# Interleaving the second attention's first projections with the expert units of a two-layer transformer kernel, and a new order at the start of the expert stage

## Chip, cores and metric

The kernel runs on one core of a Trainium2 chip. The metric is the device time of one execution in microseconds, lower is better. The engines are PE (TensorE, matrix products), DVE (VectorE), ACT (ScalarE), POOL (GpSimd) and SP (SyncE, which here only issues DMAs). Each takes its instructions in program order; semaphores tie them together.

## What is computed

Two pre-norm layers run on 4 sequences of 512 tokens with 256 features, in float32. In this cut, `ln` is a layer norm.

```python
x = x + attention0(ln(x))   # 16 heads of 128, 8 kv heads, window 128, rms norm, rope
x = x + moe(ln(x))          # 16 experts, top 6, inner 176, plus a shared MLP, inner 352
x = x + attention1(ln(x))   # 16 heads of 16, full softmax, bias bo
x = x + mlp(ln(x))          # ternary weights, dff 1024, exact gelu

# moe: probs = softmax(xf @ gate_w.T); weights, chosen = top_k(probs, 6)
#      out = sum_e combine[t, e] * (silu(g_e) * u_e) @ w2_e.T + shared(xf)
```

## The kernel before

The kernel is one block of hand-ordered code for each engine. No scheduler reorders it: what stands first in an engine's code runs first there. Each float32 product is made of float32r halves (high and low), so PE transposes a tile into PSUM, ACT keeps the high part in SBUF, and DVE subtracts it from the PSUM value for the low part. This chain of three is called keep and split below.

**The expert stage** (here "the units") is a loop over k = 0 to 157. Units 0 to 31 are the shared MLP, two for each of the 16 token tiles. Units 32 to 157 are the 126 places, each 128 gathered token rows of one expert: 63 for token group 0 (sequences 0 and 1) and 63 for group 1. In iteration k PE does `gate_up(k)`, six products, reads the expert number of the next unit, then `turn_act(k - 1)` (two transposes of the gated activation), `turn_row` of the row tile for unit k + 2, and `down(k - 2)`, five products. ACT and DVE have loops of the same k.

**Ahead of the units** `turn_row`, `keep_row` and `split_row` prepare the first eight token tiles in PSUM banks 0 and 1, so tile q waits for the split of tile q - 2 (`wait(pe, row_split, q - 1)`), and `logits` computes the router. DVE's `route` (parts 0 to 4) and `place_tokens` (parts 5 to 8) turn the logits into `index` (which place each token's row goes to); `ROUTE_AT` says in which iteration each part stands, `RANKS_AT` where PE counts the ranks. POOL normalizes the tokens (`rstd(i)` then `rows_apply(i)` for sequence i, after DVE's `norm_stats(i, i)`), computes the low parts of four experts' weights (`low_weights`), and then scatters: `scatter(g)` sends the rows of group g to DRAM in 48 indirect DMAs. ACT's `high_weights(n)` makes the high part of expert weights, and waits for the low part of the one two before it.

**SP** loads the row tile of place j (`load_rows(j)`, a ring of 3, 136 KB) and stores the result of place j - 8 (`store_y`, a ring of 4, 128 KB) in one loop. The first `load_rows` of a group waits for all 48 scatters of it.

**Into the second attention.** `gather(b)` on POOL adds the expert results back to the residual of sequence b in 24 indirect DMAs; gather(0) begins when group 0's results are stored. Then `low_heads` (low parts of the attention weights), `rstd`, `norm_apply` of sequence 0, which `first_heads` on PE transposes from iteration `TURN1_AT` = 145. `project_tile` makes a q or k tile (four of them, `split_tile` is their keep and split), `project_values` the two value halves. SP's `keep_copies` writes q and k to DRAM six times 256 KB for each of two tiles, and `stack_pair` reads one pair of heads back (two times 256 KB). `pair_step` is the attention loop: 8 head pairs of 8 steps for each sequence. In step n = 4 of sequence 0, DVE computes the norm statistics of sequence 1, POOL applies them, and PE turns the result in step (5, 2). Before that POOL has a queue: `memset` of `v1` and `nm1`, then 16 of the 48 gathers of sequences 2 and 3 (`gather_some(16)`), which wait for the last stored result of group 1.

## Time and profile before

| | us |
|---|---|
| median of 3 runs | 1392.24 |
| lowest and highest | 1388.25, 1394.64 |
| the profiled execution | 1393.14 |
| its span in the profile | 1391.4 |

| engine | busy us | share |
|---|---|---|
| PE | 1261.1 | 91% |
| DVE | 1057.4 | 76% |
| ACT | 800.8 | 58% |
| POOL | 769.3 | 55% |

The profile gives each engine's busy time in 40 equal slices of 34.8 us, the clock that PE was granted in them (1.2 or 2.4 GHz, or a mean of both), and rows in order of time. A row has the start, the duration, the engine, the line, the operation with the tiles it writes and reads, and in brackets how long the engine had been idle and what ended that. A row with x4 merges four instructions. "issue" is a wait that the profile ascribes to nothing.

### The profile page before, as it was taken

Reading aid. Unit: us, or ns where it says so; the run is one execution under the profiler, and the core shown is the slowest. Engines: PE = TensorE matmul, PEld = TensorE weight load, DVE = VectorE, ACT = ScalarE, POOL = GpSimd, SP = SyncE. Lnnn points to the kernel's source line nnn. Section 1 sums busy time; section 2 is a strip of 40 time slices with the busy share of each in tenths; the row PEclk is TensorE's granted clock in tenths of the full one; section 3 lists DMA queues with packets and bytes.
Section 4 is the critical chain, followed back from the end, with each engine's and each line's share of the span. In section 5 each row is a group of like instructions: output and inputs, shape, how many; then the busy total and the mean of one; then the engine's idle time right before and its main releaser. Section 6 shows DMA issues by size and latency. Waiting matters only on the chain.

```text
span 1391.4 us, 27615 instructions
## 1 busy us (share of the span) xinstructions
PE 1261.1 (91%) x7958; PEld 1017.3 (73%) x7958; DVE 1057.4 (76%) x3034; ACT 800.8 (58%) x2273; POOL 769.3 (55%) x906
## 2 busy tenths in 40 slices
PE   4799999999999999968699999999577689999898
PEld 3588988998899889768688899999333244444477
DVE  6889999999999999868567666666364557788455
ACT  3765566556555655546455666665144466766655
POOL 5766666665676566767606605882617574324121
PEclk9999999999999999969999999999766899999999
DMA  5299710000000000343236748993734665332001
GB/s 180 79 343 282 226 48 2 1 2 1 1 1 1 1 2 1 110 180 137 105 92 208 231 133 201 199 201 114 175 94 99 144 151 144 118 117 66 0 20 42
DMA packets 98930, 148.00 MB, mean 106 GB/s; under 512 B 10244, under 2 KB 76164, under 8 KB 98308
## 3 DMA queue, kind: packets, MB, share of 16 engines
q1 hardware_dynamic: 79604, 118.02, 26.8%
q0 software_dynamic: 19184, 28.23, 9.9%
q8 instruction: 72, 1.18, 0.4%
q14 instruction: 70, 0.57, 0.1%
HBM read 101.81 MB, written 75.15 MB: 127 GB/s over the span
## 4 chain that ended last, share of the span: by engine, by line
PE 45%; POOL 18%; DVE 14%; issue 7%; DMA 4%; ACT 3%; SPq 1%; DVEq 0%; POOLq 0%; ACTq 0%
POOL x_res L672 6%; PE ps L2021 4%; POOL xs L662 4%; PE ps L2060 3%; PE ps L1689 3%; PE ps L1776 3%; PE ps L1691 3%; PE ps L1690 3%; PE ps L1732 3%; POOL rope L604 2%; PE ps L2156 2%; DVE ssum L975 2%; POOL rms L602 2%; PE ps L2179 2%; DVE qkn L964 2%
## 5 line engine op out<-in xcount | busy, mean ns | idle before, releaser
L1252 DVE TENSOR_REDUCE nm<-ps 128x1 f32<-128x512 f32 x256 | 166.1, 684 | 101.8 <-PE ps L2021 101.2
L672 POOL DMA_INDIRECT x_res<-ys,index x96 | 149.0, 1552 | 86.7 <-DMA ys<-y_out 52.4
L1609 ACT ACTIVATE pT<-ps 128x512 f32<-128x512 f32 x256 | 143.2, 598 | 89.9 <-PE ps L2034 88.4
L2021 PE MATMUL ps<-kst,qst 64*128 64x512 f32 x256 | 108.9, 503 | 32.4 <-DMA kst<-copies 30.9
L1073 DVE SCALAR_TENSOR_TENSOR act_in<-ps,w_col,sg 128x176 f32<-128x176 f32 x252 | 72.5, 329 | 85.4 <-ACT sg L1516 85.0
L1689 PE MATMUL ps<-wqkv_lo,xnT_hi 128*128 128x512 f32 x256 | 126.4, 494 | 8.3 <-DVE xnT_lo L878 3.0
L604 POOL TENSOR_TENSOR rope<-rope 128x384 f32<-128x384 f32 x128 | 132.7, 1037 | 0.0
L2021 PEld LDWEIGHTS ps<-kst,qst 64*128 64x128 f32 x256 | 45.8, 206 | 104.8 <-DVE nm L1252 43.3
L1776 PE MATMUL ps<-qkT 128*128 128x128 f32 x896 | 121.6, 276 | 0.1
L600 POOL TENSOR_TENSOR msq<-ssum,eps_sum 128x3 f32<-128x3 f32 x128 | 25.2, 197 | 171.1 <-DVE ssum L975 171.1
L2034 PE MATMUL ps<-qsm,kst 64*128 64x512 f32 x256 | 113.1, 499 | 5.3 <-ACT pT L1609 4.8
L602 POOL TENSOR_TENSOR rms<-msq,minus_half 128x3 f32<-128x3 f32 x128 | 110.5, 863 | 10.0
L1431 ACT ACTIVATE rope<-ps 128x384 f32<-128x384 f32 x128 | 62.8, 491 | 84.4 <-PE ps L1691 84.0
L1776 PEld LDWEIGHTS ps<-qkT 128*128 128x128 f32 x896 | 110.6, 192 | 0.9 <-issue 0.4
L1416 ACT ACTIVATE probT<-ps 128x256 f32<-128x256 f32 x128 | 49.3, 385 | 106.7 <-PE ps L1805 80.7
L662 POOL DMA_INDIRECT xs<-late_rows,index x72 | 73.4, 1019 | 65.4 <-DVE index L1170 43.8
L1464 ACT ACTIVATE yT<-ps,nmax 128x128 f32<-128x128 f32 x256 | 92.6, 375 | 25.8 <-DVE nmax L955 25.5
L1516 ACT ACTIVATE sg<-ps 128x176 f32<-128x176 f32 x158 | 50.2, 318 | 93.7 <-PE ps L1864 92.1
L939 DVE TENSOR_TENSOR yT<-yT,rsums 128x256 f32<-128x256 f32 x112 | 102.2, 912 | 2.6
L1691 PE MATMUL ps<-wqkv_hi,xnT_hi 128*128 128x512 f32 x256 | 102.9, 402 | 0.0
L1690 PE MATMUL ps<-wqkv_hi,xnT_lo 128*128 128x512 f32 x256 | 102.4, 400 | 0.0
L1732 PE MATMUL ps<-parted,v 128*128 128x256 f32 x384 | 99.3, 381 | 2.0 <-POOL parted L590 1.6
(283 smaller groups left out, 4186.4 us busy)
## 6 DMA issues: line engine op xcount, KB each, us to landing
xs<-in_c_zero SPq DMA_DIRECT2D x2, 8568.0 KB, 82.3
yT<-xs SPq DMA_DIRECT2D x126, 136.0 KB
ys<-y_out SPq DMA_DIRECT2D x126, 128.0 KB
w_raw<-in_wexp SPq DMA_DIRECT2D x1, 10944.0 KB, 37.1
wex<-w_raw SPq DMA_DIRECT2D x16, 608.0 KB, 7.4
copies<-qk_hi SPq DMA_DIRECT2D x32, 256.0 KB
qst<-copies SPq DMA_DIRECT2D x32, 256.0 KB, 2.6
kst<-copies SPq DMA_DIRECT2D x32, 256.0 KB, 3.0
```

The costliest lines, as they stand in the source:

```text
L602: nc.gpsimd.tensor_tensor(rms[:, s, :], msq[:, s, :], minus_half[:, 0:3], ALU.pow).then_inc(rms_ready, 1)
L604: nc.gpsimd.tensor_tensor(rope1[:, s, :], rope1[:, s, :], rope2[:, s, :], ALU.add).then_inc(rotated, 1)
L662: nc.gpsimd.indirect_dma_start(out=x_rows[g][:, :], out_offset=bass.IndirectOffsetOnAxis(ap=index[:, t, e:e + 1], axis=0), in_=rows_in(t), ...
L672: nc.gpsimd.indirect_dma_start(out=x_res[:, t, :], out_offset=None, in_=y_rows[GROUP_OF[b]][:, :], in_offset=bass.IndirectOffsetOnAxis(ap= ...
L1252: V.tensor_reduce(nm1[:, n % 2, t, col:col + 1], ps[:, 1 + s1_slot(p), :], AX.X, ALU.max, negate=True).then_inc(s1_max, 1)
L1609: A(pT1[:, u % 2, 2 * (m % 2) + h, c, :], ps[:, 4 + e % 2, :], ACT.Exp, scale=SCALE1).then_inc(p1_ready, 1)
L1689: MM(out, left[0], right[1], start=first, stop=False, skip_group_check=True)
L1690: MM(out, left[1], right[0], start=False, stop=False, skip_group_check=True)
L1691: return MM(out, left[0], right[0], start=False, stop=last, skip_group_check=True)
L1732: ins = MM(ps[:, 6, 0:2 * P], v0[:, (m if part else m - GROUPS) % V_RING, :], parted[:, r, part].rearrange("p h f -> p (h f)"), start=part ...
L1776: ins = MM(bank[:, h, part, :], qkT[:, m % K_RING, h, :], qkT[:, (m if part else m - GROUPS) % K_RING, 2, :], start=not alone(m) and h == ...
L2021: MM(ps[:, 1 + s1_slot(p), :], qst[rows, n % STACK_RING, t * P:(t + 1) * P], kst[rows, n % STACK_RING, :], start=True, stop=True).then_inc ...
```

## The change

The line numbers of the changed kernel differ from those of the kernel before: PE's transposes of rows are L1830 before, DVE's index line L1170 is L1180 after, POOL's norm lines L563 and L641 are L572 and L650, and SP's L482, L487, L512 and L524 are L488, L493, L506 and L518.

It has these parts:

1. The first eight row tiles rotate over four PSUM banks, and PE turns three tiles ahead of the logits.
2. Statistics and scales of the norm (`bn_mv`, `ln_ve`, `ln_rs`) have two copies. The norm of sequence 2 stands behind the first expert's low weights on POOL, that of sequence 3 behind the second's; DVE's statistics of sequence 3 move from before the row splits into iteration 2. The router's parts move to earlier iterations.
3. PE does `turn_row` ahead of `turn_act` in each iteration.
4. The norm of sequence 0 for the second attention starts in iteration 122 instead of 132, its transposes in 128 instead of 145, the four q and k tiles are made in iterations 133 to 139 and the values in 151 and 153. `gather(1)` moves behind the norm and bias of sequence 0. `v1` is set 15 units before the end.
5. SP's copies (at j = 112 and 116) and four stacked pairs (at j = 118 to 121) move into the loop of loads and stores. The memory layout moves so that these tiles are free by then.

```diff
+ROW_BANKS = (0, 1, 4, 5)
...
+        norm_slot = lambda i: i % 2 if i < BATCHES else 0
-        LN1_AT = UNITS - 26
-        ROUTE_AT = ({0: 0, 1: 1, 2: 1, 3: 1, 4: 2, 5: 3, 6: 3, 7: 5, 8: 6},
+        LN1_AT = UNITS - 36
+        ROUTE_AT = ({0: 0, 1: 0, 2: 0, 3: 0, 4: 1, 5: 1, 6: 1, 7: 4, 8: 5},
...
-        RANKS_AT = (1, 41)
+        RANKS_AT = (0, 41)
...
-        TURN1_AT = LN1_AT + 13
+        TURN1_AT = LN1_AT + 6
+        HEADS_AT = (133, 135, 137, 139)
+        VALUES_AT = (151, 153)
+        STACKS_AT = (118, 119, 120, 121)
...
+            for j in range(SLOTS + 8):
+                if j < SLOTS:
+                    load_rows(j)
+                if j >= 8:
+                    store_y(j - 8)
+                if j == 112:
+                    keep_copies(0, 0)
+                if j == 116:
+                    keep_copies(0, 1)
+                if j in STACKS_AT:
+                    stack_pair(0, STACKS_AT.index(j))
...
-                if n == 6:
-                    rstd(2)
-                if n >= 6:
-                    rows_apply(2, (n - 6,))
             low_weights(SHARES)
+            rstd(2)
+            rows_apply(2, range(TT))
+            low_weights(SHARES + LOW_BY_POOL[1])
             rstd(3)
             rows_apply(3, range(TT))
-            for e in LOW_BY_POOL[1:]:
+            for e in LOW_BY_POOL[2:]:
                 low_weights(SHARES + e)
             scatter(0)
...
             gather(0)
-            gather(1)
...
             add_bias(0)
-            pool.wait_ge(y_used, UNITS)
+            gather(1)
+            pool.wait_ge(y_used, UNITS - 15)
             nc.gpsimd.memset(v1[:], 0.0).then_inc(c_consts_ready, 1)
...
-            dve.wait_ge(xn_ready, 3 * TT)
-            norm_stats(3, 3)
             for q in range(GT):
                 split_row(q)
             for k in range(UNITS + 2):
                 if k in LOW_AT:
                     low_weights(SHARES + LOW_AT[k])
+                if k == 2:
+                    dve.wait_ge(xn_ready, 2 * TT)
+                    norm_stats(3, 3)
...
-                wait(pe, row_split, q - 1 if q < GT else q)
+                wait(pe, row_split, q - 3 if q < GT else q)
...
-                if k == UNITS:
-                    pe.wait_ge(xnT_ready, KT)
-                    pe.wait_ge(wc_split, 2)
-                    project_tile(0, 0, 0, 6, xnT1)
-                if k == UNITS + 1:
-                    project_tile(0, 0, 1, 7, xnT1)
+                if k in HEADS_AT:
...
+                    project_tile(0, n // 2, n % 2, 6 + n % 2, xnT1)
+                if k in VALUES_AT:
...
+                    project_values(0, half, 6 + half, xnT1)
...
                 first_heads(k)
-                if 0 <= k - 1 < UNITS:
-                    turn_act(k - 1)
                 q = row_after(k)
                 if q is not None:
                     turn_row(q)
+                if 0 <= k - 1 < UNITS:
+                    turn_act(k - 1)
```

POOL between the end of the first attention and the scatters, before: both norms stand ahead of three of the four low weights (`wex<-wex`), and DVE has sent the statistics of sequence 3 long before.

```order
625 L648 TENSOR_TENSOR wex<-wex 128x960
626 L651 TENSOR_TENSOR wex<-wex,w_t 64x256
627 L563 TENSOR_TENSOR ln_rs<-ln_ve,minus_half 128x4
628 L641 TENSOR_SCALAR late_rows<-x_res,bn_mv,ln_rs 128x256 x4
629 L648 TENSOR_TENSOR wex<-wex 128x960
630 L651 TENSOR_TENSOR wex<-wex,w_t 64x256
```

The same place in the changed kernel, up to the first scatter:

```order
623 L658 TENSOR_TENSOR wex<-wex 128x960
624 L661 TENSOR_TENSOR wex<-wex,w_t 64x256
625 L572 TENSOR_TENSOR ln_rs<-ln_ve,minus_half 128x4
626 L650 TENSOR_SCALAR late_rows<-x_res,bn_mv,ln_rs 128x256 x4
627 L658 TENSOR_TENSOR wex<-wex 128x960
628 L661 TENSOR_TENSOR wex<-wex,w_t 64x256
629 L572 TENSOR_TENSOR ln_rs<-ln_ve,minus_half 128x4
630 L650 TENSOR_SCALAR late_rows<-x_res,bn_mv,ln_rs 128x256 x4
...
635 L672 DMA xs<-xn,index 8064x272 x24
```

Row 629 is the norm of sequence 3; two low weights and the scatters now stand behind it. What it waits for is DVE's `ln_ve`, which in the changed kernel stands here, behind the index and iteration 1:

```order
1504 L1177 MAX places<-rank 128x8 x8
1505 L1180 TENSOR_SCALAR index<-places 128x64
1506 L1081 TENSOR_TENSOR act_in<-ps,sg 128x176
1507 L1081 TENSOR_TENSOR act_in<-ps,sg 128x48
1508 L1090 TENSOR_TENSOR xnT_lo<-ps,xnT_hi 128x256
1509 L839 BN_STATS bn_st<-x_res 128x6 x4
1510 L842 MEMSET spare 128x1
1511 L844 BN_AGGR bn_mv<-bn_st 128x2 x4
1512 L846 TENSOR_SCALAR ln_ve<-bn_mv 128x4
```

Before, it stood ahead of the first row split:

```order
1475 L1200 TENSOR_TENSOR gate<-lg,gate 128x2x16
1476 L829 BN_STATS bn_st<-x_res 128x6 x4
1477 L832 MEMSET spare 128x1
1478 L834 BN_AGGR bn_mv<-bn_st 128x2 x4
1479 L836 TENSOR_SCALAR ln_ve<-bn_mv 128x4
1480 L1050 TENSOR_TENSOR wex<-ps,wex 128x256 x8
1481 L1094 TENSOR_REDUCE lg<-ps 128x128
```

Eight splits, the router and one iteration changed places with the four statistics.

SP in the changed kernel, at j = 112: the six copies (`copies<-qk`) stand between the row load (`yT<-xs`) of place 112 and that of place 113. Before, they stood behind the last store.

```order
237 L488 DMA yT<-xs 128x272
238 L493 DMA ys<-y_out 128x256
239 L506 DMA copies<-qk_hi 8x16x512 x2
240 L506 DMA copies<-qk_lo 8x16x512
241 L506 DMA copies<-qk_hi 8x16x512
242 L506 DMA copies<-qk_lo 8x16x512
243 L506 DMA copies<-qk_hi 8x16x512
244 L488 DMA yT<-xs 128x272
245 L493 DMA ys<-y_out 128x256
```

## Rows read from the trace of the kernel before

**Rows 1.** The page's 40 slices: PE's granted clock in tenths of full speed

```profile
PEclk9999999999999999969999999999766899999999
```

**Rows 2.** PE in order of time (columns as told above): four waits

```profile
694.96 0.69 PE L1830 MATMUL ps<-ident,yT 128*128 128x128 f32 x2 [9.97 <-DMA yT<-xs]
...
946.70 0.66 PE L1975 MATMUL ps<-ident,xn 128*128 128x128 f32 x4 [1.65 <-POOL xn L721]
...
997.89 6.00 PE L2021 MATMUL ps<-kst,qst 64*128 64x512 f32 x10 [13.01 <-DMA kst<-copies]
...
1017.15 0.79 PE L2021 MATMUL ps<-kst,qst 64*128 64x512 f32 x1 [7.33 <-DMA kst<-copies]
```

**Rows 3.** POOL in order of time: rows of sequence 3, low weights, first scatter

```profile
598.88 4.84 POOL L641 TENSOR_SCALAR late_rows<-x_res,bn_mv,ln_rs 128x256 f32<-128x256 f32 x4
603.68 2.23 POOL L648 TENSOR_TENSOR wex<-wex 128x960 fp32r<-128x960 f32 x1
...
607.18 2.24 POOL L648 TENSOR_TENSOR wex<-wex 128x960 fp32r<-128x960 f32 x1 [0.46 <-ACT w_t L1488]
...
623.86 1.90 POOL L662 DMA_INDIRECT xs<-xn,index  x1 [7.56 <-issue]
```

**Rows 4.** DVE in order of time: statistics of sequence 3, router, places

```profile
594.71 1.41 DVE L829 BATCH_NORM_STATS2 bn_st<-x_res 128x6 f32<-128x256 f32 x4 [0.32 <-POOL late_rows L641]
...
607.77 1.79 DVE L1098 TENSOR_TENSOR lg<-lg,gmax 128x128 f32<-128x128 f32 x1
...
611.94 0.28 DVE L1102 TENSOR_REDUCE gsum<-gmark 128x8 f32<-128x128 f32 x1
...
615.51 0.21 DVE L1122 TENSOR_SCALAR chosen<-gmark 128x128 f32<-128x128 f32 x1
...
620.11 0.28 DVE L1146 TENSOR_TENSOR fills<-counts,steps_n 128x128 f32<-128x128 f32 x1
...
622.80 0.20 DVE L1170 TENSOR_SCALAR index<-places 128x64 int32<-128x64 f32 x1
```

**Rows 5.** PE in order of time: second row tile and third, logits between them

```profile
598.13 0.69 PE L1830 MATMUL ps<-ident,xn 128*128 128x128 f32 x2
...
599.33 0.69 PE L1830 MATMUL ps<-ident,xn 128*128 128x128 f32 x2
```

**Rows 6.** POOL in order of time: gathers, setting `v1`, norm of sequence 1

```profile
848.35 1.65 POOL L672 DMA_INDIRECT x_res<-ys,index  x1 [52.37 <-DMA ys<-y_out]
...
977.09 1.80 POOL L756 MEMSET v<- 128x2048 f32 x1 [27.91 <-PE ps L1927]
...
980.37 1.64 POOL L672 DMA_INDIRECT x_res<-ys,index  x1 [0.35 <-issue]
...
1040.67 1.04 POOL L563 TENSOR_TENSOR ln_rs<-ln_ve,minus_half 128x4 f32<-128x4 f32 x1 [26.85 <-DVE ln_ve L836]
```

**Rows 7.** Group of POOL's gathers from 400 to 1000 us: count, busy us, mean ns, idle

```profile
L672 POOL DMA_INDIRECT x_res<-ys,index x59 | 91.4, 1548 | 70.9 <-DMA ys<-y_out 52.4 <-issue 16.8 <-DMA x_res<-ys,index 1.7
```

**Rows 8.** PE in order of time: first and last product of one q tile

```profile
972.70 0.40 PE L1689 MATMUL ps<-xnT_lo,wqk_hi 128*128 128x512 f32 x1
...
973.87 0.40 PE L1691 MATMUL ps<-xnT_hi,wqk_hi 128*128 128x512 f32 x1
```

**Rows 9.** SP's issues in order of time: first and sixth copy, first stack

```profile
978.74 1.33 SPq L512 DMA_DIRECT2D copies<-qk_hi  x2
...
984.28 2.36 SPq L512 DMA_DIRECT2D copies<-qk_hi  x1
993.30 0.34 SPq L524 DMA_DIRECT2D qst<-copies  x1
```

**Rows 10.** Chain that ended last (start, us, what): a row load behind four larger loads

```profile
838.99 5.42 DMA yT<-xs
```

**Rows 11.** Stretches: length, busy of PE, PEld, DVE, ACT, POOL; clock, DMA share, GB/s

```profile
840.00:844.00 4.00, 4.00 (x31) 3.78 (x30) 2.57 (x10) 2.53 (x8) 0.00 (x0) 1.00 0.98 311
...
860.00:864.00 4.00, 4.00 (x31) 3.72 (x30) 2.60 (x13) 2.55 (x8) 3.39 (x3) 1.00 0.97 207
```

More of the change, by code:

```diff
@@ L114, in build @@
         bn_st = sb("bn_st", [P, TT, 6])
-        bn_mv = sb("bn_mv", [P, TT, 2])
-        ln_ve = sb("ln_ve", [P, TT])
-        ln_rs = sb("ln_rs", [P, TT])
+        bn_mvs = [sb(f"bn_mv{i}", [P, TT, 2]) for i in range(2)]
+        ln_ves = [sb(f"ln_ve{i}", [P, TT]) for i in range(2)]
+        ln_rss = [sb(f"ln_rs{i}", [P, TT]) for i in range(2)]
+        bn_mv, ln_ve, ln_rs = bn_mvs[0], ln_ves[0], ln_rss[0]
         minus_half = sb("minus_half", [P, 16])
@@ L217, in build @@
         xnT1 = [sb(f"xnT1_{part}", [P, KT, SEQ], F32R, part_c) for part in ("hi", "lo")]
+        qk1 = [sb(f"qk1_{part}", [P, 2, 2, SEQ], F32R, part_c) for part in ("hi", "lo")]
+        qst = sb("qst", [P, STACK_RING, SEQ], F32R, part_c)
+        kst = sb("kst", [P, STACK_RING, SEQ], F32R, part_c)
+        nm1 = sb("nm1", [P, 2, TT, P], where=part_c)
+        v1 = sb("v1", [P, TT, HEADS1 * VW], where=part_c)
         wm1 = sb("wm1", [P, KT, DFF], where=part_c)
@@ L224, in build @@
         sb("gap_c1", [P, 48], where=part_c)
-        qk1 = [sb(f"qk1_{part}", [P, 2, 2, SEQ], F32R, part_c) for part in ("hi", "lo")]
-        qst = sb("qst", [P, STACK_RING, SEQ], F32R, part_c)
-        kst = sb("kst", [P, STACK_RING, SEQ], F32R, part_c)
-        v1 = sb("v1", [P, TT, HEADS1 * VW], where=part_c)
-        nm1 = sb("nm1", [P, 2, TT, P], where=part_c)
         qsm = sb("qsm", [P, 2, SEQ], F32R, part_c)
@@ L535, in _ @@
                     keep_copies(b, 0)
-                for n in range(2 if b == 0 else 0, PAIRS):
+                for n in range(STACK_RING if b == 0 else 0, PAIRS):
                     if b >= 1 and n == PAIRS_T:
@@ L560, in rstd @@
             def rstd(i):
+                ln_rs, ln_ve = ln_rss[norm_slot(i)], ln_ves[norm_slot(i)]
                 pool.wait_ge(ln_var, i + 1)
@@ L1049, in split_row @@
                 high, low = x_parts(q)
-                V.tensor_tensor(low, ps[:, q % 2 if q < GT else 0, 0:D], high, ALU.subtract).then_inc(row_split, 1)
+                V.tensor_tensor(low, ps[:, ROW_BANKS[q % 4] if q < GT else 0, 0:D], high, ALU.subtract).then_inc(row_split, 1)
             def pick_weight(i):
@@ L1230, in _ @@
                 first_heads(k)
-            def split_tile(b, tile, which, bank=0):
-                dve.wait_ge(qk1_high, b * 4 + (2 * tile + which + 1))
-                V.tensor_tensor(qk1[1][:, tile, which, :], ps[:, bank, :], qk1[0][:, tile, which, :], ALU.subtract
-                                ).then_inc(qk1_split, 1)
-            for n in range(4):
-                split_tile(0, n // 2, n % 2, 6 + n % 2)
             def pair_step(b, n, new, old, following, places=range(2 * TT)):
@@ L1584, in _ @@
                 first_heads(k)
-            act.wait_ge(y_used, UNITS)
-            for n in range(4):
-                split_tile(0, n // 2, n % 2, 6 + n % 2, False)
-            act.wait_ge(c_consts_ready, 2)
-            for half in range(2):
-                keep_values(0, half, False, 6 + half)
             def keep_raw(b, off):
@@ L2121, in pair_step @@
                         project_out(b - 1, 1)
-            for which in range(2):
-                pe.wait_ge(qk1_split, which + 1)
-                project_tile(0, 1, which, 6 + which, xnT1)
-            for half in range(2):
-                pe.wait_ge(qk1_split, 3 + half)
-                project_values(0, half, 6 + half, xnT1)
             pe.wait_ge(act_ready, UNITS)
```

59 lines of the change are left out of this document (36 added, 23 removed).

## Prediction

> **What bounds the kernel now.** I read PE's clock by slices first [rows 1]. It is full but for slice 18 (591 to 626 us) and slices 29 to 32 (974 to 1113 us). So there are two seams, the start of the expert stage and the step into the second attention, and the change works at both. Then I read the waits there, in order of time.
>
> At the first seam PE comes to the first expert's row load at 685.0 us and waits 9.97 us for it, to 694.96 [rows 2]. That load waits for 48 scatters, which POOL issues from 623.86: scatters, landing and load make 71.1 us. POOL had been idle for 7.56 us before the first one, since DVE wrote `index` at 622.80 to 623.00 [rows 3, 4]. So the scatters bound this stage. Whatever moves their start moves all that follows one for one, and the shared units have 9.97 us to spare.
>
> In the units PE bounds. From iteration 30 (694.96) to iteration 145 (946.70 less its wait of 1.65) a unit takes 2.175 us [rows 2], and PE is busy in whole stretches at full clock [rows 11].
>
> At the second seam the last unit's products end at 977.1, which is when POOL sets `v1` [rows 6]. PE starts `pair_step` at 997.89 after 13.01 us of waiting for the stacks, and waits again 7.33 us before pair 2 [rows 2]. What ends last there is the norm of sequence 1: POOL starts its 16 gathers at 980.37, ends them at 1013.8, waits 26.85 us for DVE's statistics and starts `ln_rs` at 1040.67 [rows 6], 63.6 us after the last unit. The rest of the kernel follows from that.
>
> **The start of the expert stage.** The four banks: between the transposes at 598.13 and 599.33 lie 1.20 us, filled with logits and without idle time in PE [rows 5]. PE itself is the bound there at half clock, and the banks don't shorten this pace. Taking the statistics of sequence 3 (from 594.71, 2.1 us with their sums [rows 4]) from ahead of the first split lets the first logits start 1.2 us sooner, and turning three tiles ahead gives as much: the router's step on `lg` moves from 607.77 to about 605.2. It took 1.79 us beside POOL's low weight of 607.18 to 609.42 [rows 3, 4]; in the changed kernel POOL stands still then, and I take 0.3 us, as `gsum`, of the same size, has 0.28. ACT's exponent is ready at 606.0; `chosen` ends 3.78 us behind the start of `gsum` (611.94 to 615.72 [rows 4]), so 609.8; PE's ranks and the copies of them take some 1.6 us with one `gated` between; the places take 2.89 us (620.11 to 623.00 [rows 4]). So `index` is written at 614.3, 8.7 us sooner.
>
> But POOL doesn't come to the scatters by then. `rstd(3)` stands ahead of them and waits for the statistics, which DVE now computes in iteration 2, behind the index, `gated(1)` and `split_act(0)`: 614.3 + 0.8 + 2.1 = 617.2. Then POOL still has 1.04 [rows 6] and 4.84 for the norm and twice 3.0 for low weights (603.68 to 607.18 less 0.46 idle [rows 3]), with gaps 12.2 us, so the first scatter starts at 629.4 in place of 623.86. **Cost: 5.6 us**, on the path. ACT's high part of expert 4 waits for the third low weight, so the shared units come about as much later; the 9.97 us cover that. Bounds: 3 us if DVE reaches the statistics sooner, 8 us if POOL's steps stretch beside DVE's.
>
> This rests on a DVE step that I shortened. The Trainium skill (SBUF — State Buffer, SBUF: two separate sides) says that VectorE and GpSimd take turns on a shared pair of ports, a whole instruction at a time. The 1.79 us, which end as POOL's instruction ends, agree; were it something else, the index would come 1.5 us later and the cost were 7.1 us.
>
> **In each unit** `turn_row` goes ahead of `turn_act`. Both take 0.22 us of PE, both are followed by keep and split, and both results are needed an iteration later, so I take 0. At most it fills some of PE's few waits (1 us in all); at 694.96 it puts one `turn_act` behind the wait: **0.4 us**.
>
> **Extra work in the units.** A q tile is six products, 972.70 to 973.87 and one more of 0.23: 1.40 us [rows 8]; twelve value products of half the width take as long. Six such blocks are 8.4 us. Two of them stood in iterations 158 and 159, where they covered one keep and split of 0.4: the last unit ends 2.4 us sooner for it. The transposes at iteration 145 waited 1.65 us for POOL [rows 2]; now POOL has only `gather(0)` before them. It starts at 848.35 + 6.0 [rows 6] and takes 44.4 us, 24 at 1.55 and 0.30 between them [rows 7]; the last one lands at about iteration 122 (901), where DVE waits for it: 1.0 us. `gather(1)` then runs from 918 to 962, `v1` is set by 965, and ACT needs it in iteration 151, at 970. **Sum: 8.4 - 2.4 - 1.65 + 1.0 = 5.4 us.**
>
> **The copies in SP's loop.** This is the unknown. Before, six copies took from 978.74 to 986.64 to issue and were landed by 993.3 [rows 9]: 14.6 us for 1.5 MB beside gathers. With gathers the unit stage moves 207 GB/s at a DMA share of 0.97, without them up to 311 [rows 11]. The copies of tile 0 are issued behind iteration 139, at 701.0 + 109 x 2.175 + 5.6 = 943.7, while `gather(1)` runs. The load of place 113 is behind them and lands some 15.6 us later; PE needs it four units later, 8.7 us. That is 7 us of waiting. The copies of tile 1 come at j = 116, about 959, as the gathers end: 1.5 MB and the loads of four units, 2 us over the slack. The stacks are 0.5 MB per unit beside 0.26, at 311 GB/s 2.45 us per unit: 1 us in all. A long wait brings half clock for some 4 us: 1.5 us. **Cost: 11.5 us.** The lower bound is from 838.99, where four loads of 1.15 MB went in front of a row load: it landed after 5.42 us [rows 10], and PE was busy through it [rows 11]: 1 us for all. The upper bound is both sets of copies at 14.6 us each and as much for the stacks, 43.8 us less twice the slack of 8.7: 26 us.
>
> The Trainium skill (DMA: Bandwidth & Descriptors, Queues, rings and completion order) says that descriptors of one ring are taken in ring order and that an engine turns between rings by packets. The first half would be the wait above; by the second the gathers, on a ring of their own, keep their part beside the copies. The 14.6 us agree with both.
>
> **From the last unit to the norm.** The gathers start 3.3 us after the last unit (977.1 to 980.37, the last store with it [rows 6]), and 16 at 1.85 take 29.6 us: POOL is ready after 33.0 us. On the other side PE starts pair 0 about 1 us after the last unit, and DVE has the statistics some 31.4 us later: 11.9 for two pairs (997.89 to 1009.8), 23.5 from 1017.15 to the norm at 1040.67 [rows 2, 6], less 4 for the full clock. That is 32.4, so the gathers end last. Before it was 63.6: **gain 30.6 us**.
>
> **The sum.** 5.6 + 0.4 + 5.4 + 11.5 - 30.6 = -7.7 us. From 1393.14, the profiled execution (0.9 over the median of the runs), this gives 1385.4 us.
>
> **The rivals.** *The DMAs are absorbed* (cost 1 to 4 us): gain about 17 us, 1376. For it is the load of 838.99; against it, that no gathers ran then. *SP's queue blocks the units*: slower than before. The place is j = 112 to 121; row loads and stores wait while SP issues and then while the copies land. It turns the sum positive from a cost of 19.2 us; at 26 us the time is 1400. For it are the 2.36 us of one issue [rows 9] and the share of 0.97 [rows 11]; against it, that the gathers end midway. *The clock stays low*: if the waits for rows leave PE at half clock when the pairs start, DVE's side takes 36.4 us and ends last, 3.4 us later: 1389. *The scatters start sooner, as the router's table would have it*: with the index, near 615, a gain of 9 where I have a cost of 5.6: 1371. Against it is the order of POOL's rows.
>
> **How the numbers follow.** A measurement of this kernel can tell 0.5%, 7 us, from no change: below 1385.3 is faster, above 1399.2 slower. My forecast (DMA cost 5 to 18 us, the low clock included) gives 1379 to 1393 and has 0.62, half of it on either side of 1385.3. Absorbed DMAs have 0.17, blocked units 0.17 (0.10 of it over 1399.2, with clock losses on top), early scatters 0.04. The range of 8 in 10 takes in the absorbed DMAs and the better part of the blocked units: 1374 to 1397. Faster: 0.31 + 0.17 + 0.04 = 0.52. Same: 0.31 + 0.07 = 0.38. Slower: 0.10.
>
> **What the changed kernel's profile would show.** DVE's index near 614 us and POOL's first scatter near 629, behind a wait for `ln_ve`: if it is before 624, that term is wrong. A wait of PE for a row load at iteration 143, near 952 us, of some 7 us, and smaller ones after it: if there is none, the DMAs are absorbed; if they sum to over 19, the units are blocked. `pair_step` within 2 us of the last unit, no wait for `kst` before pair 2, and `ln_rs` of sequence 1 right behind a gather, 33 us after the last unit. The prediction would be wrong at its root if the time from that `ln_rs` to the end of the span were not what it was before (350.7 us).

## The result and the profile after

The changed kernel takes 1404.5 us (median of 6 runs, 1400.6 to 1409.3) beside 1389.9 for the kernel before: ratio 1.0095, 95% interval 1.0072 to 1.0118. It is slower by about 1%. The forecast was 1385.4, with a range that ended at 1397. The profiled execution took 1400.6 us with a span of 1398.9, 7.5 more than before. The medians lie 14.7 us apart: the profiled execution of the kernel before was 3.3 us above its median, that of the changed kernel 3.9 below. The traces can only divide the 7.5.

Line numbers of the changed kernel stand some ten behind those of before. The first seam, DVE in order of time, then POOL (start, us, engine, line, what, idle time before it and what ended it):

```profile
605.32 0.29 DVE L1108 TENSOR_TENSOR lg<-lg,gmax 128x128 f32<-128x128 f32 x1
...
613.52 0.20 DVE L1180 TENSOR_SCALAR index<-places 128x64 int32<-128x64 f32 x1
...
614.33 1.39 DVE L839 BATCH_NORM_STATS2 bn_st<-x_res 128x6 f32<-128x256 f32 x4
```

```profile
616.49 1.04 POOL L572 TENSOR_TENSOR ln_rs<-ln_ve,minus_half 128x4 f32<-128x4 f32 x1 [12.06 <-DVE ln_ve L846]
617.63 4.84 POOL L650 TENSOR_SCALAR late_rows<-x_res,bn_mv,ln_rs 128x256 f32<-128x256 f32 x4
...
628.84 1.72 POOL L672 DMA_INDIRECT xs<-xn,index  x1 [0.30 <-POOL wex L661]
...
697.37 0.96 POOL L672 DMA_INDIRECT xs<-late_rows,index  x1 [0.30 <-issue]
```

`index` is there 9.3 us sooner than in [rows 4], and the first scatter starts 5.0 us later than in [rows 3], behind 12.06 us of waiting for statistics. The scatters themselves then take 2.1 us longer.

PE in order of time, the waits that stand where [rows 2] stood, and the first row of the pairs:

```profile
702.05 0.69 PE L1841 MATMUL ps<-ident,yT 128*128 128x128 f32 x2 [12.74 <-DMA yT<-xs]
...
923.86 0.66 PE L1986 MATMUL ps<-ident,xn 128*128 128x128 f32 x4 [0.53 <-POOL xn L729]
...
973.10 0.69 PE L1841 MATMUL ps<-ident,yT 128*128 128x128 f32 x2 [10.70 <-DMA yT<-xs]
...
986.55 0.44 PE L1841 MATMUL ps<-ident,yT 128*128 128x128 f32 x2 [2.02 <-DMA yT<-xs]
...
1015.58 0.69 PE L2037 MATMUL ps<-kst,qst 64*128 64x512 f32 x2 [0.52 <-issue]
```

The waits for `kst` are gone; in their place are two for row loads. The last unit ends at 1015.06 (before: 977.0), 38 us later. SP's issues show why the row loads were late (q tile 0's copies, the row load behind them, the last copy of tile 1 and the load behind that):

```profile
954.95 1.33 SPq L506 DMA_DIRECT2D copies<-qk_hi  x2
956.33 1.41 SPq L506 DMA_DIRECT2D copies<-qk_lo  x1
957.78 1.79 SPq L506 DMA_DIRECT2D copies<-qk_hi  x1
959.62 1.07 SPq L506 DMA_DIRECT2D copies<-qk_lo  x1
960.73 1.93 SPq L506 DMA_DIRECT2D copies<-qk_hi  x1
962.76 1.31 SPq L488 DMA_DIRECT2D yT<-xs  x1
...
979.30 1.20 SPq L506 DMA_DIRECT2D copies<-qk_hi  x1
980.61 1.09 SPq L488 DMA_DIRECT2D yT<-xs  x1
```

The load issued at 962.76 comes 9.7 us behind the one ahead of it, and PE gets its rows at 973.10. In the stretches of 956 to 984 us (length; busy us of PE, PEld, DVE, ACT, POOL; clock, DMA share, GB/s) the second one, 13 us long, has PE busy for 2.23 us while the DMA engines are at 0.96:

```profile
956.00:960.00 4.00, 2.91 (x21) 2.47 (x19) 2.53 (x12) 1.90 (x6) 3.12 (x3) 1.00 0.84 156
960.00:973.00 13.00, 2.23 (x15) 1.97 (x15) 0.76 (x2) 1.33 (x4) 8.96 (x6) 0.77 0.96 208
```

Behind the units: POOL's first and last gather, then the norm of sequence 1, and the windows of 10 us in which the pairs start.

```profile
1017.92 1.56 POOL L682 DMA_INDIRECT x_res<-ys,index  x1 [36.72 <-DMA ys<-y_out]
...
1045.80 1.55 POOL L682 DMA_INDIRECT x_res<-ys,index  x1 [0.30 <-issue]
1051.58 1.05 POOL L572 TENSOR_TENSOR ln_rs<-ln_ve,minus_half 128x4 f32<-128x4 f32 x1 [4.23 <-DVE ln_ve L846]
```

```profile
1010.00:1020.00 10.00, 8.00 (x38) 5.25 (x36) 6.02 (x15) 2.57 (x8) 1.78 (x2) 0.91 0.17 57
1020.00:1030.00 10.00, 9.29 (x27) 5.00 (x28) 8.21 (x14) 4.54 (x7) 8.48 (x6) 0.50 0.53 71
1030.00:1040.00 10.00, 9.91 (x32) 4.95 (x34) 8.69 (x14) 6.51 (x12) 8.40 (x6) 0.50 0.67 129
```

`ln_rs` comes 36.5 us behind the last unit (before 63.6) and 10.9 us later than in [rows 6]. The gathers are done 4.2 us before DVE's statistics, since PE works through the first pairs at half clock (1.2 GHz, the 0.50 of both later windows). The clock was full when the pairs began (at 1015.58) and fell some 2.5 us later:

```profile
1016.00:1018.00 2.00, 1.50 (x5) 0.44 (x3) 1.85 (x4) 0.00 (x0) 0.08 (x1) 1.00 0.20 70
1018.00:1020.00 2.00, 1.91 (x4) 0.90 (x4) 2.00 (x5) 0.00 (x0) 1.70 (x2) 0.53 0.00 0
```

On the page slice 29 has 9 where [rows 1] has 7, and slice 30 has 6 as before:

```profile
PEclk9999999999999999969989999998967899999999
```

**Where the 38 us of the units are.** SP issues a row load each time a unit's rows are turned, so the times of these issues, after less before, show where the units lose. (This counts the rows of the trace, in which the first nine loads are one. The 105th is the load of place 113, behind the first copies. "Place 3", "25", "105" in the expectations below are such rows too.)

```
issue  before     after   act_first  copies_behind   both   both_spread  both_by_act
0      692.81     +7.1      +6.5        +6.2         -3.4      -4.3         -4.4
12     737.19     +8.8      +6.4        +7.4         -3.5      -4.8         -6.2
24     764.02    +11.9      +6.3       +10.5         -3.5      -4.8         -6.2
60     840.40    +11.6      +6.3       +10.3         -3.7      -5.0         -6.7
96     916.14    +15.5      +9.1       +13.7         -2.2      -3.3         -5.7
104    933.02    +20.0     +13.7       +18.2         +2.5      +1.2         -0.4
109    943.51    +37.1     +30.6       +18.0        +19.5      +7.3         +3.6
117    962.23    +37.8     +29.9       +17.3        +22.6     +12.8         +9.8
```

In the changed kernel 7.1 us are lost at the start, 4.8 from there to issue 24, 3.6 from 24 to 96, 4.5 from 96 to 104 (the four head tiles), and 17.8 behind it. The columns to the right are of the experiments.

### The profile page after: what moved, and what is told of

Its sections match the earlier page's. It is cut to its first block, busy times and chain, and to the rows that moved or that the text cites. A ratio compares the mean times of both kernels' runs of the same rounds, so it can differ in the third digit from the quotient of the medians.

```text
span 1398.9 us, 27612 instructions
## 1 busy us (share of the span) xinstructions
PE 1263.5 (90%) x7958; PEld 1016.9 (73%) x7958; DVE 1062.7 (76%) x3034; ACT 800.3 (57%) x2273; POOL 769.7 (55%) x906
## 4 chain that ended last, share of the span: by engine, by line
PE 49%; DVE 15%; POOL 14%; issue 6%; DMA 4%; ACT 3%; SPq 1%; DVEq 0%; POOLq 0%; ACTq 0%
POOL xs L672 4%; PE ps L2037 4%; PE ps L1700 3%; PE ps L1787 3%; PE ps L1701 3%; PE ps L1702 3%; PE ps L2076 3%; PE ps L1743 3%; PE ps L1841 3%; PE ps L1874 2%; PE ps L1873 2%; PE ps L1875 2%; POOL rope L613 2%; PE ps L2166 2%; DVE ssum L985 2%
## 5 line engine op out<-in xcount | busy, mean ns | idle before, releaser
L2037 PE MATMUL ps<-kst,qst 64*128 64x512 f32 x256 | 108.4, 499 | 13.6 <-DMA kst<-copies 11.1
L1534 ACT ACTIVATE xnT_hi<-ps 128x256 fp32r<-128x256 f32 x158 | 60.8, 385 | 82.7 <-PE ps L1913 76.8
```

The source lines that it names most:

```text
L2037: MM(ps[:, 1 + s1_slot(p), :], qst[rows, n % STACK_RING, t * P:(t + 1) * P], kst[rows, n % STACK_RING, :], start=True, stop=True).then_inc ...
```

## Experiments

Two theories stood at the start: the order of transposes on TensorE costs 3 to 5 us, and the copies in SP's loop cost 17; the rivals were the late scatters' own traffic and the extra work.

**The order, undone and alone.** In the changed kernel (act_first), and the other way round in the kernel before (row_first_alone):

```diff
-                q = row_after(k)
-                if q is not None:
-                    turn_row(q)
                 if 0 <= k - 1 < UNITS:
                     turn_act(k - 1)
+                q = row_after(k)
+                if q is not None:
+                    turn_row(q)
```

> The changed kernel with the activations' transposes ahead of the rows' ones again, the rest as changed. The units of places 15 to 24 took 2.5 us each in the changed kernel against 2.1 before, and from place 3 to place 25 it lost about 3.5 us. Theory: the order on TensorE is the cause, since a row's transposes in front put each activation's chain (transposes, keep, split) 0.2 us later while DVE also routes the second group. Then these units take 2.1 to 2.2 us again and the time falls by 3 to 5 us. Rival: the loss comes from the later scatters, which still land beside these units; then the slow stretch stays and the time is within 1 us of the changed kernel.

> The kernel before with only the order on TensorE changed: the rows' transposes ahead of the activations' ones. Theory (the order costs by itself): 3 to 5 us slower than before, 1393 to 1395 where before is 1390, with units of 2.5 us while DVE routes the second group. My forecast's term: 0.4 us. Rival (it costs only beside late scatters): no difference above 1 us.

act_first took 1395.5 us (1.0026, 1.0009 to 1.0043), 9.0 less than the changed kernel; row_first_alone took 1400.2 (1.0058, 1.0035 to 1.0080), 9.1 more than the kernel before. By these medians the order costs 9 us, give or take 4, twice what I had read from the trace, and by itself too. The traces place less of it in the units: the last unit ends 8.3 us sooner in act_first than in the changed kernel, and 4.4 us later in row_first_alone than before (981.45), where 3 us more are lost between the last unit and the norm of sequence 1. act_first's column stays flat from issue 0 to 60: the loss from 0 to 24 is the order's.

PE's weight loads show where it waits. Three in a row in row_first_alone, and two of the kernel before at the same time (groups in order of time; "issue": it waited for nothing the profile shows):

```profile
758.04 0.20 PEld L1830 LDWEIGHTS ps<-ident,yT 128*128 128x128 f32 x2 [0.58 <-issue]
...
760.55 0.20 PEld L1830 LDWEIGHTS ps<-ident,yT 128*128 128x128 f32 x2 [0.60 <-issue]
...
763.07 0.20 PEld L1830 LDWEIGHTS ps<-ident,yT 128*128 128x128 f32 x2 [0.55 <-issue]
```

```profile
757.10 0.20 PEld L1902 LDWEIGHTS ps<-ident,act_in 128*128 128x128 f32 x2 [0.19 <-issue]
...
759.25 0.20 PEld L1902 LDWEIGHTS ps<-ident,act_in 128*128 128x128 f32 x2 [0.19 <-issue]
```

Ahead of them stands `find_owner`, which reads one expert number from SBUF into a register of TensorE's sequencer. The view of its line (duration in ns: least, median, most; first and last start), row_first_alone and before in nearly the same stretch:

```profile
L1846 PEldq TENSOR_LOAD <-owner_i x7: 621/741/790, 754.4 to 769.6; - x7
```

```profile
L1846 PEldq TENSOR_LOAD <-owner_i x9: 297/312/795, 754.2 to 771.7; - x9
```

The read takes 0.30 us in most units, and 0.62 to 0.79 in these seven of row_first_alone. From 735 to 800 us I set each read of both kernels against the start of POOL's last issue of a scatter: the 15 that began 0.08 to 0.29 us behind one took 0.43 to 0.80 us, the seven still closer 0.39 to 0.46, those between 0.3 and 0.6 us behind one 0.30 to 0.56, and those 0.6 us or more behind one 0.30 to 0.34. POOL issues one each 1.27 us. A unit stretched by 0.4 us lasts 2.53, two of POOL's periods, so the next read meets the same moment: the units stay in step with POOL at their slowest. In the kernel before two reads in a row met it (0.80 us at 764.82, 0.59 at 767.37), and then the units fell out of step again.

From 690 to 735 us another part shows: row_first_alone's row transposes wait 3.7 us in four waits for DVE's split of the row before, where the activations' ones waited 2.0. DVE splits the row last in its iteration, behind its routing steps, and the transpose that needs it now stands first.

**The read left out.** `one_owner` takes away the reads but one; all expert units use one expert's weights. `one_owner_act_first` does it with the old order.

```diff
-                owner_of[i] = nc.tensor.value_load(owner_i[0:1, i:i + 1], min_val=0, max_val=EXPERTS - 1)
+                if i == 0:
+                    owner_of[0] = nc.tensor.value_load(owner_i[0:1, PLACES[0] - 1:PLACES[0]], min_val=0, max_val=EXPERTS - 1)
+                owner_of[i] = owner_of[0]
```

> The changed kernel with TensorE reading one expert number from SBUF for all units in place of one in every unit, so all expert units use one expert's weights; every product is still done. In the changed kernel this register load takes 0.30 us in most units, but 0.62 to 0.78 in ten units in a row from 759 to 777 us, where POOL issues scatters every 1.27 us, and there a unit takes 2.5 us. Theory: this load, which stands just ahead of the rows' transposes, makes most of the slow stretch, held in step with POOL's issues. Then there are no units of 2.5 us in a row there, the gaps ahead of the transposes (27.6 us in sum from 695 to 960) shrink to under 8, and the units end 12 us or more sooner; in all 1384 to 1392 us. Rival: the gaps come from DVE's late split of the row, which the transposes wait for; then the units of 2.5 us stay, and less than 4 us are gained.

> The changed kernel with one expert number read for all units (all expert units use one expert's weights) and the activations' transposes first. With the rows' ones first it took 1393.0 us. It asks what the order costs where TensorE reads no expert number: with the reads it cost 8 to 9 us. Theory (most of the order's cost is the read stretched by POOL's issues, the rest a wait for DVE's late row split): within 4 us of 1393.0, so 1389 to 1393. Rival (the order costs by waits for the row split alone): 7 us or more, 1386 or less.

one_owner took 1393.0 us (1.0008, 0.9990 to 1.0025), 11.5 less than the changed kernel, and from issue 12 to 24 it gained 0.5 us on the kernel before where the changed one lost 3.1: the slow stretch is gone. The time is 1 us above the range that I expected, and the last unit ends 9.3 us sooner (1005.80) and not 12. one_owner_act_first took 1389.8 (0.9984, 0.9968 to 0.9999). So the order costs 3.2 us without the reads and 9 with them: about two thirds of its cost hangs on the reads, by medians of which each is sure to 2 or 3 us. That the rest is the waits for DVE's split agrees with the rows but was not tested alone. The reads also cost every unit some 0.1 us, as the units' pace without them shows (issue 24 to 84: 7.0 us gained on the kernel before).

**The statistics early.** The changed kernel with `norm_stats(3, 3)` ahead of DVE's splits, as before:

```diff
+            dve.wait_ge(xn_ready, 2 * TT)
+            norm_stats(3, 3)
             for q in range(GT):
                 split_row(q)
...
-                if k == 2:
-                    dve.wait_ge(xn_ready, 2 * TT)
-                    norm_stats(3, 3)
```

> The changed kernel with the statistics of sequence 3 ahead of DVE's first split again, the rest as changed. Theory: DVE's statistics behind the index are what POOL's norm, its low weights and so the scatters wait for; then POOL does the norm and the low weights without its wait of 12 us, the first scatter starts at 616 to 618 us in place of 628.8, index comes at 615 to 616, and the time falls by 10 to 12 us against the changed kernel (to about 1393). Rival: something else gives the start (index, or POOL slowed by DVE beside it); then the first scatter starts at 622 or later and the gain is under 6 us. Second rival: the first shared units are delayed and the scatters aren't what bounds the stage any more: the wait for the first expert row falls to near 0 and the gain is smaller than the scatters' shift.

1391.7 us (1.0002, 0.9980 to 1.0023), 12.8 less than the changed kernel. The first scatter:

```profile
618.73 1.14 POOL L672 DMA_INDIRECT xs<-xn,index  x1 [1.99 <-issue]
```

10.1 us sooner (I had expected 11 to 13), with half the wait of PE for the first row left (6.51 us). The gain of the medians isn't in this trace: its execution is the slowest of ten that lie between 1386.3 and 1397.5. Its first row load is 10.7 us sooner than the changed kernel's, and by the last one it is 3.5: until issue 84 its units lose 3.7 us more than those of the changed kernel, and from issue 104 on 3.6 us more. So of my rivals the one with 4 in 100, that the scatters start near the index, is one DVE step away.

**Copies behind the loop.** `keep_copies` and `stack_pair` of the first pairs leave the loop and stand behind it as before; heads and values stay in the units.

```diff
-                if j == 112:
-                    keep_copies(0, 0)
-                if j == 116:
-                    keep_copies(0, 1)
-                if j in STACKS_AT:
-                    stack_pair(0, STACKS_AT.index(j))
+            keep_copies(0, 0)
+            stack_pair(0, 0)
+            stack_pair(0, 1)
+            keep_copies(0, 1)
```

> The changed kernel with SP's copies and stacks of the first pairs behind its loop again, as before the change; heads and values stay in the units. Theory (the copies in the loop block the row loads): the waits for rows from place 105 on go, the last unit ends 15 to 18 us sooner (997 to 1000 us in place of 1014.9). The pairs then wait for copies and stacks, start some 20 us behind the last unit, and DVE's side ends last at the norm of sequence 1: ln_rs 50 to 55 us behind the last unit, at 1047 to 1055 where it is 1051.6. In all the time is within 5 us of the changed kernel's. Rival (the loss there comes from the second gather or from PE's extra blocks, not from the copies): the last unit ends under 6 us sooner and the time rises by 8 us or more.

1409.1 us (1.0130, 1.0083 to 1.0177), 4.6 more than the changed kernel, though the two intervals overlap. From issue 104 on its units lose nothing (18.2 to 17.3), where the changed kernel loses 17.8: against that the copies and stacks in the loop cost 18.8 us. Behind it they cost more: the last unit ends 20.5 us sooner (994.54), but `ln_rs` comes 62.0 us behind it and not 36.5, at 1056.59, since DVE's statistics come later. That is longer than the 50 to 55 I expected. To move the copies was right, and their price in the loop is what I had too low.

**The undone parts together, and the copies spread.** `both` is act_first with early statistics. `spread` is act_first with one copy behind each row load from the 112th on, and `both_spread` has all three. `gather_behind` is act_first with POOL's second gather behind the units.

```diff
-                if j == 112:
-                    keep_copies(0, 0)
-                if j == 116:
-                    keep_copies(0, 1)
+                for tile in range(2):
+                    if 0 <= j - (112, 118)[tile] < 6:
+                        copy_one(6 * tile + j - (112, 118)[tile])
```

> The changed kernel with two of its parts undone: the activations' transposes first on TensorE again, and the statistics of sequence 3 ahead of DVE's first split. Each alone took the changed kernel (1404.5 us) to 1395.5 and 1391.7. Theory: they are independent, one costs in the units and one ahead of the scatters, so together 1383 to 1385, faster than the kernel before by 0.4 to 0.6%. In the trace the row loads then stand 3 to 4 us ahead of the kernel before's until the heads begin. Rival: they overlap (the sooner scatters only meet the same slow stretch of the units); then 1388 to 1391.

> The changed kernel with the activations' transposes first (1395.5 us) and SP's twelve copies spread, one behind each row load from the 112th on, where it issued six at once behind the 112th and six behind the 116th; the stacks of two pairs behind the 119th and 121st, of the other two behind the 125th. Copies and stacks in the loop made the units 16 us longer there. Theory (a burst of copies stands ahead of a row load in SP's queue and ring): with one at a time the waits fall to under 6 us in all, the last unit ends 8 us or more sooner, and the time falls by 5 to 10 us, to 1386 to 1390. Rival (beside the second gather the DMA engines are full whatever the order): the waits stay at 12 us or more in sum and the last unit ends within 3 us of where it did.

> The changed kernel with the activations' transposes first, and the second sequence's gather (POOL) behind the units in place of beside the copies. Only the units' end is of use here: the gathers of 40 us move behind it, so the whole time rises by 30 to 45 us. Theory (copies and gather together fill the DMA engines): with no gather beside them the copies and stacks cost the units under 8 us in place of 16. Rival (SP's issues in a row and the ring's order alone hold the row loads back): the cost stays at 13 us or more.

> The changed kernel with the activations' transposes first, the statistics of sequence 3 early, and the copies one behind each row load. The first two together gave 1385.1 us, the spread copies took 5.6 us from a kernel at 1395.5. Theory (the three are independent, since the copies' cost doesn't depend on what came before): 1379 to 1381 us, faster than the kernel before by 0.7 to 0.8%. Rival (the second gather ends at a fixed time and the copies now meet more of it, since the units run earlier): 1382 to 1385.

both took 1385.1 us (0.9963, 0.9951 to 0.9974), spread 1389.9 (0.9992, 0.9978 to 1.0007), both_spread 1378.8 (0.9906, 0.9888 to 0.9924). The three gains nearly add up: 9.0, 12.8 and 5.6 are 27.4 us, and both_spread is 25.7 below the changed kernel. From issue 104 to the last the units of spread lose 11.1 us and those of both_spread 11.5, where with bursts act_first loses 16.2 and both 20.1; against copies_behind, which gains 1.0 there, each is 1.0 more. With the gather behind (one execution, 1426.9 us) bursts lose 11.2, with the DMA engines at 0.54 to 0.81 from 946 to 976 us. The first expectation for spread, under 6 us of waits, missed on the size, as did under 8 us for gather_behind: burst and gather each have a share, and something is left without either.

**Copies on another ring.** `both_by_act` has ScalarE issue the copies, one per unit from iteration 136 on. `pick_late` moves DVE's pick of the row weight behind its gating and split. `one_owner_by_act` and `one_owner_both` leave the reads of expert numbers out of both_by_act and of both; they use one expert's weights.

```diff
+                for tile in range(2):
+                    n = k - (136, 142)[tile]
+                    if 0 <= n < 6:
+                        which, copy, part = n // 3, n % 3, COPIES[n // 3][n % 3]
+                        act.wait_ge(qk1_split, 2 * tile + which + 1)
+                        act.dma_start(copies[tile, which, :, copy * HD1:(copy + 1) * HD1, :],
+                                      qk1[part][:, tile, which, :].bitcast(F32)).then_inc(copies_kept[tile], 16)
```

```diff
-                if q is not None and q >= NTILES:
-                    pick_weight(q - NTILES)
                 if k < UNITS:
                     gated(k)
                 if 0 <= k - 1 < UNITS:
                     split_act(k - 1)
+                if q is not None and q >= NTILES:
+                    pick_weight(q - NTILES)
```

> The same kernel, but ScalarE issues the twelve copies, one in each unit from iteration 136 on, and SP only the row loads, the stores and the stacks (behind the 121st, 122nd, 126th and 127th load or store). With SP the spread copies still cost the units 11 us. Theory (a row load waits because the copies stand ahead of it in SP's queue and ring): on a ring of their own they cost the units under 6 us, so the last unit ends 5 us or more sooner than with SP's spread copies; whole time 1374 to 1380, less what ScalarE's issues of 0.3 to 0.6 us cost. Rival (the DMA engines themselves are full between copies, gather, loads and stores): the loss of the units stays at 9 us or more, time 1379 to 1384. Second rival: ScalarE, busy 6 of 10 us, waits at its issues while its ring is full and holds the units itself: slower than 1384.

> The kernel with ScalarE's copies, with one step of DVE moved in every unit: the pick of a row's weight, which waits for that row's load, now stands behind the gating and the activation's split of the same iteration and not ahead of them. With the copies on ScalarE's ring, DVE's picks waited 15.8 us for loads from 932 to 986 us and TensorE's transposes themselves only 3.1 us. Theory (what is left of the copies' cost comes over DVE: a late load stops the gating, and so TensorE's next transposes): the units lose 3 us or more less there, and the time falls from 1376.6 to 1370 to 1374 us. Rival (the loads are late for everybody, since the DMA engines are 93% busy at 225 GB/s): TensorE waits for the loads instead, time 1375 to 1378. Second rival: moved behind, the pick delays each unit's row split, and the unit's pace away from the copies rises: over 1379.

> The kernel with ScalarE's copies (1376.6 us), with one expert number read for all units (all expert units use one expert's weights). From 925 to 962 us, where the copies are made, TensorE's register load of the expert number takes 0.46 to 1.69 us in place of 0.30, 9 us more in sum over twelve units. Theory (what is left of the copies' cost is this load, which shares SBUF's reading side with the copies): without the reads the copies cost the units under 5 us in place of 10.2; with 0.1 us for each of 126 reads less the whole is 18 us faster, 1356 to 1361. Rival (the DMA engines are full, row loads land late, and the long reads only fill time in which TensorE would wait anyway): the copies still cost 8 us or more, whole time 1363 to 1367.

> The changed kernel with the activations' transposes first and the early statistics (1385.1 us; SP issues the copies in two bursts of six), with one expert number read for all units. Theory (in bursts the row loads behind the copies in SP's queue bound the units, not the reads): the copies cost as before or more, 18 us or over, and the whole is only the pace of 0.1 us a unit faster, 8 to 12 us: 1373 to 1377. Rival (the stretched reads make the copies' cost here too): 12 us or less for the copies, 1366 to 1371.

both_by_act took 1376.6 us (0.9895, 0.9870 to 0.9919), the fastest of the kernels that compute everything; the 2.2 us to both_spread lie within the intervals. But the units still lose 10.2 us from issue 104 to the last, where I expected under 6: the time came out as my theory had it, and the loss as its rival had it. A ring of its own is worth 1.3 us in the units beside SP's spread copies. What is waited for there from 925 to 990 us (total, times, longest):

```profile
DVE w_pick L1062 <- DMA yT<-xs: 15.8, 9, 2.6
...
PEld ps L1915 <- issue: 8.2, 10, 1.5
```

The second row is the read again. The reads in both_by_act, and for comparison in copies_behind, where nothing is copied meanwhile:

```profile
L1859 PEldq TENSOR_LOAD <-owner_i x12: 461/1065/1685, 925.6 to 962.1; - x12
```

```profile
L1855 PEldq TENSOR_LOAD <-owner_i x14: 297/300/369, 956.2 to 985.8; - x14
```

They look like the cause and are not. Without them (one_owner_by_act, 1369.1 us; 0.9837, 0.9812 to 0.9863) the units lose 10.0 us there (the whole is above both ranges that I had expected), and PE waits for the row loads instead, as in these of its waits:

```profile
937.05 0.44 PE L1843 MATMUL ps<-ident,yT 128*128 128x128 f32 x2 [2.56 <-DMA yT<-xs]
...
942.11 0.69 PE L1843 MATMUL ps<-ident,yT 128*128 128x128 f32 x2 [2.08 <-DMA yT<-xs]
```

one_owner_both (1383.5 us; 0.9934, 0.9909 to 0.9959) says the same of the bursts: 20.9 us without the reads, 20.1 with them. Its time fell by 1.6 us where I expected at least 8, though its profiled execution has `ln_rs` 6.7 us sooner than that of both; its five executions lie between 1377.9 and 1384.4, and the difference stays open. pick_late took 1381.2 us (0.9934, 0.9908 to 0.9961), 4.7 more than both_by_act: behind issue 104 the units lose 10.8 us, much as before, and from issue 0 to 84 they lose 5.6 us on the kernel before where those of both_by_act gain 2.7. My theory for it fell, its second rival held. What is left of the copies' cost is in waits for row loads. The stretch in both_by_act, and one of the kernel before, beside its gathers and without copies:

```profile
940.00:960.00 20.00, 13.81 (x90) 11.54 (x88) 8.37 (x36) 8.09 (x24) 14.27 (x11) 1.00 0.93 225
```

```profile
930.00:940.00 10.00, 10.00 (x74) 9.35 (x74) 6.98 (x30) 6.16 (x20) 9.02 (x6) 1.00 0.98 198
```

The DMA engines are at 0.93 in the first, and no change of order on SP, DVE or TensorE took this part away. But their load alone doesn't explain it: in the second they are at 0.98 and PE is busy for all 10 us, and with bursts and no gather much the same is lost at a lower share. Why the row loads come late beside the copies stays open. That fewer or larger transfers would help was not tried.

## Why the prediction was wrong

By its own steps, against the trace (the forecast started from the profiled execution of the kernel before, 3.3 us above the median it has now):

- **The first seam, 5.6 us: nearly right.** `index` was forecast at 614.3 and came at 613.5; DVE's step on `lg` took 0.29 us with POOL standing still (1.79 beside it, [rows 4]). The Trainium skill (SBUF — State Buffer, SBUF: two separate sides) has VectorE and GpSimd take turns on a shared pair of ports, a whole instruction at a time; the two durations agree. The first scatter came at 628.84, forecast 629.4. By the first row it had become 7.1 us, since the scatters took 2.1 us longer.
- **The order in each unit, 0.4 us: wrong, 9 us by the medians, some 6 of it by issue 104 in the trace.** The step was "both results are needed an iteration later, so I take 0". What failed is that I looked at the results and not at what each transpose waits for (DVE's last split of the iteration), nor at the read of the expert number just ahead of the first one.
- **Extra work, 5.4 us: right in size, as far as shown.** It was not undone alone. copies_behind ends at 17.3, of which 6.2 are the start's and 5.7 the order's: 5.4 are left over. From issue 96 to 104 the four head tiles cost 4.3 to 4.7 us in the kernels in which SP issues the copies. PE's wait for `xn` is 0.53 us in place of 1.65.
- **Copies in SP's loop, 11.5 us: the waits right, the size wrong.** They cost 18.8 us, just under the 19.2 from which, by the prediction, its sum turns. The wait at the load of place 113 was forecast as 7 us, near 952; it was 10.7, ending at 973.10, with 2.02 more at 986.55. The row behind the copies waited for six issues of up to 1.9 us as well as for the landing, and the gather was still running (both_by_act and gather_behind: 10 to 11 us; in bursts beside it: 16 to 21). One copy per unit took 8.6 of the 20.1 us of both away with SP still issuing them, a ring of their own 1.3 more, and half stayed. The Trainium skill (DMA: Bandwidth & Descriptors, Queues, rings and completion order) says that on a DMA engine a ring's descriptors are taken in its order. The 10.70 us wait behind a burst agrees; that the ring of its own gave so little more shows that this order is not what remains, and what does stays open.
- **From the last unit to the norm, 33.0 us: 36.5.** What failed is "less 4 for the full clock" on DVE's side: PE was at half clock from 1020 to 1040 us, and that side ended last by 4.2 us. The rival "the clock stays low" has the number, 36.4, but by luck: its condition, PE at half clock from waits for rows when the pairs start, didn't occur, as the clock was full until 1018. In all twelve kernels with copies and stacks in the loop and the gathers as changed this stretch takes 36.1 to 37.0 us. The rival had been given no chance of its own, only a part in the forecast.
- **Behind the norm, 0: 3.4 us less.** From `ln_rs` to the end of the span it is 347.3 us and not 350.7, which the prediction named as a sign of being wrong at its root. It is no gain of the change that the runs show: the stretch takes 347.3 to 351.1 us in the sixteen traces, 350.9 in act_first.

Summed at the norm: 7.1 at the start, 5.7 for the order, 5.4 for the extra work and 18.8 for the copies are 37.0 of the 38.0, and 1.0 stays unassigned; less 27.1 behind the last unit makes the 10.9 us by which `ln_rs` is late, and less 3.4 the 7.5 of the span. Against that the forecast of -7.7 missed by 15.2 us (by 22.4 against the medians, of which the traces leave 7 undivided): 7.3 by the copies, 5.3 by the order, 3.5 by the clock, 1.5 by the scatters and the 1.0 unassigned, less the 3.4 behind. The range missed since it had "same" and "slower" hang on the copies alone; the order was priced as a certainty.

## What to carry to other kernels

When two steps of equal length change places, compare what each waits for, and what the sequencer does between them (register reads have no row among busy time, and a gap put down to "issue" just ahead of a step is where to look). When transfers go in front of loads that a loop needs, price the issue time of each, the landing and the traffic beside them as a sum, not the largest of them; and spread them (another queue gave only 1.3 us more here). A step that frees one engine early is worth nothing where the order on the next one holds the gain back: here an index 9.3 us sooner made the scatters 5.0 us later, and moving one block of DVE's work back made them 5 us sooner than before.

## What was not expected of the hardware

- TensorE's read of one number from SBUF into a register takes 0.30 us, but 0.43 to 0.80 us when it begins 0.08 to 0.29 us behind the start of POOL's issue of a scatter (behind that of a gather, 8 of 11 such reads of before and copies_behind stayed at 0.30 to 0.34), and up to 2.08 us (act_first, six reads from 951 to 977 us, median 1.59) while 1.5 MB are copied out of SBUF. What it shares with them the traces don't say.
- Such a read can lock a loop to another engine's period: in row_first_alone units of 2.1 us ran at 2.5 for 20 us (751.8 to 771.9), two of POOL's issues of 1.27 us each.
- SP's issue of a row load takes 0.32 us and of a copy 0.57 at the least, but from the fourth copy in a row 1.3 to 1.7 us without a gather beside it (gather_behind) and 1.5 to 2.4 with one (both; 1.1 to 1.9 in the changed kernel). Behind such a burst a row load too took 1.3 us to issue.
